# A perceiver block with eight experts: the down product on the two row halves of the array, in two turns

### What is the reference?

```python
def _L0_ffn_ref(x, Wg, Wu, Wd, Wr, temperature):
    weights = _golden_weights(x, Wr, temperature)
    gate = jnp.einsum('btd,edf->betf', x, Wg)
    up = jnp.einsum('btd,edf->betf', x, Wu)
    h = jax.nn.silu(gate) * up
    e_out = jnp.einsum('betf,efd->betd', h, Wd)
    out = jnp.einsum('bte,betd->btd', weights, e_out)
    return out
...
x = x + _L0_xattn_ref(_layernorm(x), mask, ctx_2048, ctx_2048, wq, wk, wv, wo)
x = x + _L0_attn_ref(_layernorm(x), w_qkv, w_out)
x = x + _L0_ffn_ref(_layernorm(x), Wg, Wu, Wd, Wr, temperature)
```

### What was edited?

Each matmul over 128 contracted rows becomes two over 64 rows, of which one reads partitions 0 to 63 and the other 64 to 127. In the first turn (`turn` 0) token tile 0 takes the lower half and tile 1 the upper half of all eight chunks of a group; in the second turn they swap. The two tiles are issued alternately, into their two banks. Between the turns of a group TensorE waits for a new semaphore that the last matmul of the first turn raises. The unit of the first half of a group is given back in the second turn. Both tiles of a group are summed by its last two matmuls.

```diff
+        y_first_turn = sem("y_first_turn")
...
                 for g in range(2):
-                    for half in range(2):
-                        k = u0 + 8 + 2 * g + half
-                        if g == 0:
-
-                            pe.wait_ge(h_split, 8 * e + 4 * (half + 1))
-                        elif half == 0 and more:
-                            pe.wait_ge(xg_done, 4 * e + 8)
-                        if half == 0:
-                            pe.wait_ge(y_done, 4 * e + 1)
-                        unit_ready(k, PER_EXPERT, e)
-                        for n in range(NT):
+                    for turn in range(2):
+                        if turn == 1:
+                            pe.wait_ge(y_first_turn, 2 * e + (g + 1))
+                        for half in range(2):
+                            k = u0 + 8 + 2 * g + half
+                            if turn == 0:
+                                if g == 0:
+                                    pe.wait_ge(h_split, 8 * e + 4 * (half + 1))
+                                elif half == 0 and more:
+                                    pe.wait_ge(xg_done, 4 * e + 8)
+                                if half == 0:
+                                    pe.wait_ge(y_done, 4 * e + 1)
+                                unit_ready(k, PER_EXPERT, e)
                             for c in range(4):
                                 cc = 4 * half + c
-                                rows_of = slice(n * R, n * R + P)
                                 cols = slice(c * HALF, (c + 1) * HALF)
-                                ins = three(ps[:, Y_BANK[g] + n, :], h_hi[:, cc, rows_of], h_lo[:, cc, rows_of],
-                                            hi[k % RING][:, cols], lo[k % RING][:, cols], cc == 0, cc == C - 1)
-                            if half == 1:
-                                ins.then_inc(y_ready, 1)
-                        if half == 0:
-                            ins.then_inc(unit_used, 1)
+                                w_hi, w_lo = hi[k % RING][:, cols], lo[k % RING][:, cols]
+                                for p, (a, w) in enumerate(((h_hi, w_hi), (h_hi, w_lo), (h_lo, w_hi))):
+                                    for n in range(NT):
+                                        rows = half_rows((n + turn) % 2)
+                                        ins = pe.matmul(ps[:, Y_BANK[g] + n, :], a[rows, cc, n * R:n * R + P],
+                                                        w[rows, :], start=(cc == 0 and turn == 0 and p == 0),
+                                                        stop=(cc == C - 1 and turn == 1 and p == 2))
+                                        if half == 1 and turn == 1 and c == 3 and p == 2:
+                                            ins.then_inc(y_ready, 1)
+                            if turn == 1 and half == 0:
+                                ins.then_inc(unit_used, 1)
+                        if turn == 0:
+                            ins.then_inc(y_first_turn, 1)
```

### Where does the old version spend its time?

How to read it: one execution, slowest core, us unless ns; L and a number is a source line. 1 busy time by engine, 2 the same in 40 slices (tenths; PEclk the granted TensorE clock), 3 DMA queues, 4 the chain that set the end, 5 groups by cost and what they waited for, 6 DMA issues and landing times.

```text
span 1211.3 us, 19253 instructions
## 1 busy us (share of the span) xinstructions
PE 1187.2 (98%) x7992; PEld 951.8 (79%) x7992; DVE 573.0 (47%) x882; ACT 434.0 (36%) x476; POOL 88.5 (7%) x66
## 2 busy tenths in 40 slices
PE   7999999999999999999998999999999999999996
PEld 7876554444456788888878989999898989999895
DVE  6313111111013674636565756656474756556465
ACT  3111222222223231135432544454534544444441
POOL 0000000000000000000001111111212112011202
PEclk9999999999999999999998999999999999999998
DMA  9435799999999243312334666676677666676732
GB/s 365 164 143 218 279 395 396 410 405 396 398 394 350 71 174 104 104 35 88 133 122 155 202 210 209 215 209 228 192 254 203 214 208 204 229 211 206 208 138 34
DMA packets 45078, 268.78 MB, mean 222 GB/s; under 512 B 5624, under 2 KB 5768, under 8 KB 16736
## 3 DMA queue, kind: packets, MB, share of 16 engines
q1 hardware_dynamic: 35616, 241.39, 54.4%
q0 software_dynamic: 9408, 26.62, 9.2%
HBM read 253.82 MB, written 14.16 MB: 221 GB/s over the span
## 4 chain that ended last, share of the span: by engine, by line
PE 94%; DVE 4%; ACT 1%; DMA 1%; issue 0%; POOLq 0%; SPq 0%; ACTq 0%; DVEq 0%
PE ps L1434 24%; PE ps L1435 23%; PE ps L1436 23%; PE ps L1677 8%; PE ps L1551 7%; DVE lo L951 1%; PE ps L1932 1%; DVE stats L955 1%; PE ps L1504 1%; DMA raw<-weights 1%; ACT hi L660 1%; PE ps L1774 1%; PE ps L1758 1%; PE ps L1448 1%; PE ps L1635 1%; PE ps L1573 0%
## 5 line engine op out<-in xcount | busy, mean ns | idle before, releaser
L1434 PE MATMUL ps<-act_hi,hi 128*128 128x240 f32 (+2 forms) x720 | 219.3, 305 | 1.8 <-DVE act_lo L977 1.1
L1436 PE MATMUL ps<-act_hi,lo 128*128 128x240 f32 (+2 forms) x720 | 218.9, 304 | 0.0
L951 DVE TENSOR_TENSOR lo<-raw,hi 128x2048 fp32r<-128x2048 f32 (+1 forms) x67 | 149.1, 2226 | 83.9 <-ACT hi L660 83.0
L951 DVE TENSOR_TENSOR lo_late<-raw,hi_late 128x2048 fp32r<-128x2048 f32 x56 | 128.3, 2292 | 120.0 <-ACT hi_late L660 119.2
L660 ACT ACTIVATE hi<-raw 128x2048 fp32r<-128x2048 f32 (+1 forms) x67 | 124.3, 1859 | 84.8 <-PE ps L1436 83.5
L1434 PEld LDWEIGHTS ps<-act_hi,hi 128*128 128x128 f32 x720 | 135.9, 189 | 18.2 <-issue 8.9
L1434 PE MATMUL ps<-act_hi,hi_late 128*128 128x240 f32 x512 | 142.4, 278 | 0.5 <-DVE h_lo L1397 0.2
L1436 PEld LDWEIGHTS ps<-act_hi,lo 128*128 128x128 f32 x720 | 136.2, 189 | 7.0
L1435 PE MATMUL ps<-act_hi,hi 128*128 128x240 f32 x512 | 141.3, 276 | 0.0
L1436 PE MATMUL ps<-act_hi,lo_late 128*128 128x240 f32 x512 | 140.4, 274 | 0.0
L1435 PE MATMUL ps<-act_hi,hi_late 128*128 128x240 f32 x512 | 140.0, 273 | 0.0
(11 more groups left out here) (256 smaller groups left out, 1974.5 us busy)
## 6 DMA issues: line engine op xcount, KB each, us to landing
raw<-weights SPq DMA_DIRECT2D x119, 1024.0 KB
raw<-keys SPq DMA_DIRECT2D x22, 1024.0 KB
raw<-context SPq DMA_DIRECT2D x19, 1024.0 KB
raw_more<-keys SPq DMA_DIRECT2D x17, 1024.0 KB, 8.7
raw_more<-context SPq DMA_DIRECT2D x17, 1024.0 KB, 9.2
raw_last<-context SPq DMA_DIRECT2D x12, 1024.0 KB, 12.8
raw_last<-keys SPq DMA_DIRECT2D x9, 1024.0 KB, 9.1
raw_more<-weights SPq DMA_DIRECT2D x3, 1024.0 KB, 10.3
```

Of the source, the lines that this page charges most:

```text
L951: dve.tensor_tensor(part(lo, k, kind), part(raw, k, kind), part(hi, k, kind), ALU.subtract).then_inc(lo_done, 1)
L1434: pe.matmul(out, a_hi, b_hi, start=first, stop=False)
L1436: return pe.matmul(out, a_lo, b_hi, start=False, stop=last)
```

### How fast was the old version?

| | us |
|---|---|
| time, median of 3 (1212.56 to 1213.11) | 1212.64 |
| the profiled execution's own time | 1213.23 |
| its span in the trace | 1211.3 |
| TensorE matmuls busy | 1187.2 (98%) |
| TensorE weight loads busy | 951.8 (79%) |
| VectorE busy | 573.0 (47%) |
| ScalarE busy | 434.0 (36%) |
| GpSimd busy | 88.5 (7%) |
| chain that ended last: TensorE | 94% |
| mean granted TensorE clock | 0.995 |

### What did the forecast say?

TensorE was taken as the bound. Saving 14 us of gaps against 5.8 for waits, 1.6 for array changes and 2.7 for the tail gave about -4 us: 1209 us, range 1203 to 1222.

### Did it help?

The edit cost 0.86% of the run time.

| | before, us | after, us |
|---|---|---|
| time, median of four | 1212.6 (1211.96 to 1213.11) | 1223.41 (1222.47 to 1224.23) |
| span of the profiled execution | 1211.3 | 1222.4 |
| TensorE matmuls busy | 1187.2 | 1194.3 |
| mean granted TensorE clock | 0.995 | 0.993 |

The change makes the kernel slower by 10.8 us. The ratio is 1.0086, with a 95% interval from 1.0075 to 1.0098.

A forecast was written before the change was run, and what follows sets the result against it.

The forecast's parts named there:

- TensorE is the bound: Experts' part: TensorE is never idle over a fraction of a microsecond, so its instruction costs reach the end one to one.
- the row halves run at once: Down product: matmuls on the two row halves overlap, so 96 pairs take the place of 96 products per expert.
- the waits: Down product: 16 waits of TensorE for its own results, 0.36 us each, cost 5.8 us.
- the tail: Kernel end: both token tiles finish together, so the first of the last two scatters is no longer hidden, about 2.7 us.
- The changes of shape: Around the down products: 16 changes between whole and half arrays, estimated at 0.1 us each, cost 1.6 us.
- The gain is the gap between products: Down product: a row pair takes 0.215 us instead of 0.233; 768 x 0.018 saves about 14 us.
- strongest other side: Down product: a pair saves no gap, stays at 0.233 us, only costs remain, about 1222 us; slower was given 0.30.
- three costs: Down product and kernel end: waits 5.8 us, changes between whole and half arrays 1.6 us, tail about 2.7 us.
- a row of another type: Profile row of alternating column halves: 16 matmuls of 512 columns in 3.60 us, read as 0.215 us a matmul.

The follow-up runs named there:

- plain float32: The changed kernel with the down product's half products read as plain float32 instead of fp32r; 1703.99 us, on another chip.
- the bf16 run: The changed kernel with 384 streamed columns and the routing's bf16 constants as both operands of the down product's half products; 1167.92 us, on another chip.

### Why was the prediction wrong?

The forecast was 1209 us, slightly faster than before; the kernel took 1223.4 us, slower by 10.8.

**Main cause.** The pairs of half products save nothing, and everything they need is paid on TensorE, which is the bound. A pair on the two row halves takes 0.232 us, and the single product over 128 rows that it stands for took 0.233. On top come the 16 waits between turns (0.33 us each by the trace; with the first turns of both column groups ahead of the second turns, so that the wait is over before it is asked for, the kernel took 1218.1 us, 5.3 less), the change of the array's shape into and out of the half products (0.40 us per expert, about 3 us, also in that order of the turns, and absent where whole products alternate between the tiles), and the common end of the two token tiles (2.6 us in the tail; with whole products, the two tiles alternating so that they end together, the kernel took 1214.5 us, about 2 over the one before). Together 10.9 us, of 10.8 measured.

**Right: TensorE is the bound, and the row halves run at once.** The forecast read the second from the 64x64 products of the attentions, 18 ns a matmul instruction with row and column halves alternating against 30 with column halves alone. In the kernel after, both matmuls of a pair lie within one step of 0.232 us; one after the other they would have taken two. That TensorE is the bound shows in the waits: taking them away gave back in time what they cost in its trace, 5.3 us.

**Right in size: the waits and the tail.** 5.8 us were expected for the waits, 5.3 measured; 2.7 for the tail, 2.6 measured. In the tail the size is partly luck: the forecast took the 2.71 us between the last two scatters of before, which is about the time of the twelve products of the second tile between them. In the kernel after they start 1.91 us apart, and the other 0.7 us is that the span ends later after the second. The changes of shape were put at 0.1 us each, 1.6 in all, which no row or run shows; they cost 0.19 us on the way in and 0.21 on the way out, about 3 us. The Trainium skill, "TensorEngine Tiling (Array Packing)", section "Key Properties", says that a change of the tiling mode drains TensorE. The two numbers are in keeping with that; no run tells a drain from other costs of the change.

**Wrong: "The gain is the gap between products", with 768 x 0.018 us, 14 us saved.** The forecast took the 18 ns that a product (0.233 us) needs beyond 0.215 for a break between two products, which alternating halves would cover.
The forecast had named this outcome as its strongest other side, a pair that saves no gap and leaves only the costs, with 1222 us; its three costs come to 10.1 us, against 10.8 measured in all. It was given too little weight against a row of another type.

Still open is why a column of fp32r takes 0.455 ns. That it belongs to the type is borne out by plain float32 on the same tiles; the bf16 run changed the data, the loads and the place as well. Plain float32 also left the other engines and the DMA more time (a DMA share of 0.17 in its down product against 0.58), but the bf16 pairs kept full pace at 0.56. The ring buffer counts too, as the last section shows.

### What carries over to other kernels?

Before a surplus over the ideal time of a matmul is called a gap that overlap could cover, see whether it grows with the streamed columns: two column counts tell a slow stream from a break, and splitting a product leaves the streamed columns as they were. Take the price of a form from rows of the same data type, and look into the program for the type and for how many instructions a product leaves. Where partial sums of one bank must wait for each other on TensorE itself, put other banks' work between them: the same half products in another loop order gave back 5.3 of the 10.8 us.

### What was unexpected of the hardware?

The pace of fp32r differs with the ring buffer that is streamed. In the kernel before, whole products of the projections that stream one pair of ring buffers (`hi`, `lo`) and those that stream the other (`hi_late`, `lo_late`) differ, at the same shape and with the clock granted in full:

```profile
436.61 0.39 PE L1435 MATMUL ps<-lo,act_hi 128*128 128x512 f32 x1
...
439.33 0.39 PE L1435 MATMUL ps<-lo,act_hi 128*128 128x512 f32 x1
...
453.01 0.40 PE L1435 MATMUL ps<-lo_late,act_hi 128*128 128x512 f32 x1
...
455.81 0.40 PE L1435 MATMUL ps<-lo_late,act_hi 128*128 128x512 f32 x1
```

Twelve products take 2.72 us in the first stretch, 0.2267 each, and 2.80 us in the second, 0.2333 each. The other stretches of the projections follow the buffer, with means of 0.2276 and 0.2333 us. In the down product the two buffers are closer, 0.2315 to 0.232 and 0.233 us. What it is about the buffers, their place or something else, no run shows.
